# A Mamba layer and a gated feed-forward on eight cores: B and C rows spread by TensorE at the start, small norm operations on ScalarE, another placement of the stages

**Profiler page.** How to read it: one execution, slowest core, us unless ns; L and a number is a source line. 1 busy time by engine, 2 the same in 40 slices (tenths; PEclk the granted TensorE clock), 3 DMA queues, 4 the chain that set the end, 5 groups by cost and what they waited for, 6 DMA issues and landing times.

```text
span 539.1 us, 6135 instructions; the slowest of 8 cores (532.0 to 539.1 us)
## 1 busy us (share of the span) xinstructions
PE 452.7 (84%) x2136; PEld 316.9 (59%) x2136; DVE 481.6 (89%) x389; ACT 347.6 (64%) x499; POOL 419.8 (78%) x194
## 2 busy tenths in 40 slices
PE   5798566999999867699897988888878998969996
PEld 4254455577457744567446774647345785536885
DVE  4628999999889999999999899999999799999992
ACT  4468077698895655578986845668895844665600
POOL 1003688959989976857889898897989599999980
PEclk9877565888888999799997998899997799987887
DMA  7669600101388200101079500100269401000001
GB/s 191 199 182 295 226 1 0 39 1 40 114 244 262 84 20 20 39 1 40 1 221 287 194 21 20 41 0 1 64 204 272 162 21 59 1 0 0 1 1 39
DMA packets 17742, 48.64 MB, mean 90 GB/s; under 512 B 1776, under 2 KB 11440, under 8 KB 13744
## 3 DMA queue, kind: packets, MB, share of 16 engines
q1 hardware_dynamic: 17712, 48.26, 30.1%
HBM read 41.96 MB, written 6.29 MB: 89 GB/s over the span
## 4 chain that ended last, share of the span: by engine, by line
DVE 36%; PE 34%; issue 10%; ACT 9%; POOL 8%; DMA 1%; DVEq 1%; SPq 0%; ACTq 0%; POOLq 0%
DVE h L940 22%; PE yT L605 9%; PE general L501 9%; PE general L494 8%; POOL h L1009 6%; DVE drive L924 6%; DVE CPRE L856 3%; ACT decay L779 3%; POOL h L1024 2%; PE general L529 2%; ACT L632 2%; PE drive L494 1%; ACT decay_p L779 1%; DVE XN L847 1%; DVE YGT L899 1%
## 5 line engine op out<-in xcount | busy, mean ns | idle before, releaser
L1009 POOL TENSOR_TENSOR h<-h,BC 128x1024 f32<-128x1024 f32 x127 | 298.1, 2363 | 49.0 <-DVE h L940 47.5
L940 DVE TENSOR_TENSOR_SCAN h<-decay,drive 128x1024 f32<-128x1024 f32 x86 | 195.7, 2276 | 2.6 <-ACT decay L779 1.5
L605 PE MATMUL yT<-eye,h 128*128 128x128 f32 x1024 | 150.0, 300 | 32.2 <-POOL h L1009 16.3
L605 PEld LDWEIGHTS yT<-eye,h 128*128 128x128 f32 x1024 | 131.6, 155 | 67.7 <-issue 36.6
L924 DVE TENSOR_TENSOR drive<-du_p,BC 128x1024 f32<-128x1024 f32 x86 | 105.8, 1231 | 14.5 <-ACT du_p L737 7.2
L779 ACT ACTIVATE decay<-DELTA,negA 128x511 f32<-128x511 f32 x172 | 111.7, 709 | 1.5 <-DVE h L940 1.4
L940 DVE TENSOR_TENSOR_SCAN h<-decay_p,h 128x1024 f32<-128x1024 f32 x42 | 95.7, 2279 | 0.6 <-ACT decay_p L779 0.6
L779 ACT ACTIVATE decay_p<-DELTA,negA 128x511 f32<-128x511 f32 x84 | 54.4, 679 | 34.3 <-DVE h L940 34.2
L1024 POOL TENSOR_TENSOR h<-YGT,BC 128x1024 f32<-128x1024 f32 x24 | 56.7, 2361 | 7.8 <-PE yT L605 7.8
L494 PE MATMUL general<-XNT,W_g 128*128 128x512 f32 x96 | 52.3, 680 | 8.8 <-DVE XHT L906 7.1
L632 ACT ACT_TABLE_LOAD x44 | 56.5, 1283 | 1.5 <-PEq L1094 0.7
(11 more groups left out here) (91 smaller groups left out, 421.0 us busy)
## 6 DMA issues: line engine op xcount, KB each, us to landing
BC<-rows_out SPq DMA_DIRECT2D x31, 1024.0 KB, 7.5
rows_out<-xp_rows SPq DMA_DIRECT2D x4, 512.0 KB, 4.5
XHT<-out SPq DMA_DIRECT2D x4, 512.0 KB, 3.6
out<-XHT SPq DMA_DIRECT2D x8, 256.0 KB, 2.2
CPRE<-x SPq DMA_DIRECT2D x3, 512.0 KB, 10.6
out<-CPRE SPq DMA_DIRECT2D x3, 512.0 KB, 3.0
W_in<-w_in SPq DMA_DIRECT2D x2, 512.0 KB, 9.2
BC<-rows_out SPq DMA_DIRECT2D x2, 512.0 KB, 4.5
```

What stands on the lines that cost most here:

```text
L605: last = pe.matmul(yT[:, t * P:(t + 1) * P], h[:, (STEPS * b + s) % H_RING, j, t * P:(t + 1) * P], eye[:, :], is_transpose=True, start=(pa ...
L940: nc.vector.tensor_tensor_scan(h[:, g % H_RING, :, :].rearrange("p a b -> p (a b)"), decayed.rearrange("p a b -> p (a b)"), driven.rearran ...
L1009: nc.gpsimd.tensor_tensor(hs, hs, BC[:, n, 2:4, :], ALU.mult).then_inc(weighted, 1)
```

**Old kernel.**

| | before |
|---|---|
| device time, median of 3 (lowest, highest) | 538.54 us (537.59, 540.4) |
| profiled execution: its time, span of its slowest core | 541.17 us, 539.1 us |
| spans of the eight cores | 532.0 to 539.1 us |
| granted TensorE clock, mean of each core | 0.842 to 0.9 |
| VectorE / TensorE / GpSimd / ScalarE busy | 89% / 84% / 78% / 64% |
| chain that ended last | VectorE 36%, TensorE 34%, issue 10%, ScalarE 9%, GpSimd 8% |
| scan of one step (VectorE), x128 | 2276 ns |
| drive on VectorE, x86; weigh on GpSimd, x127 | 1231 ns; 2363 ns |
| one exponential of a decay (two in a step); a table load of ScalarE | 709 ns; 1283 ns |

**Computes.**

```python
xn = layernorm(x)                                  # no gain
def attn(u):                                       # second norm: gain and shift
    v = layernorm(u) * ln_g + ln_b
    xi, z = split(v @ W_in)                        # 256 -> 2 x 512
    xc = silu(causal_conv(xi, conv_w, 4 taps) + conv_b)
    dt_lo, Bm, Cm = split(xc @ W_xp, [16, 32])     # 512 -> 16 + 16 + 16
    delta = softplus(dt_lo @ W_dt + dt_bias)
    h_t = h_(t-1) * exp(delta_t * A) + (delta_t * xc_t) * B_t
    y_t = sum over 16 states of h_t * C_t
    return ((y + xc * D_skip) * silu(z)) @ W_out + u
ffn = (silu(xn @ Wg.T) * (xn @ Wu.T)) @ Wd.T       # int weights / 127, hidden 768
out = x + attn(xn) + ffn
```

**Modification.**

- First row, first two pairs: their B and C no longer come through DRAM. TensorE multiplies the 64 projected rows by a column of the identity, broadcast over 128, into `decay_p` (two rows in each of four `SPREAD` stages), and ScalarE copies that to `BC`. The first drive reads B from `decay_p` and delta x u from SBUF. `decay_p`'s zero columns are written after step 3.
- In every row, the store of the projected rows is cut in two, without the rows of delta, and each load waits only for its half.
- Rows two to four: epsilon (`VAR`), the sum's scale and the shifts (`NORM`), and the second norm (`XN2`) move from VectorE to ScalarE.
- The warming products of TensorE, once 12 on the identity, are 16 on a cleared tile, and run first. The identity is loaded after all of x. The first product of `XI` waits for one half of its input at a time, and the least recently closed bank is taken.
- `POOL_PAIRS` has 43 drives for GpSimd, before 42 (9, 11, 12, 11 in the rows; before 10, 10, 11, 11). All four plans are new.

```diff
-    ("STATS", 0): (None, None, -48.5, None), ("RSTD", 0): (None, None, None, -11.2),
-    ("NORM", 0): (None, None, -47.5, None), ("XN", 0): (None, None, -46.7, None),
-    ("SUM", 0): (None, -45.3, None, None), ("SUM", 1): (None, -43.8, None, None),
-    ("SUM", 2): (None, -38.9, None, None), ("SUM", 3): (None, -29.2, None, None), ("XN2", 0): (None, None, -48, None),
...
-    ("Z", 1): (-6.5, -0.7, None, None), ("Z", 2): (-0.9, 7.2, None, None), ("Z", 3): (7.5, 12.3, None, None),
-    ("XSILU", 0): (None, -22.1, None, None), ("ZSILU", 0): (None, 12.7, None, None),
-    ("XP", 0): (-25.7, None, None, None), ("XP", 1): (-25, -19.1, None, None), ("DT", 0): (-18.7, -13.4, None, None),
-    ("DT", 1): (-11.3, -13, None, None), ("DT", 2): (-11.3, -11.6, None, None), ("DT", 3): (-7.6, -5.5, None, None),
...
+    ("LN", 0): (-27.1, -10.15, None, None), ("LN", 1): (-21.8, 0.3, None, None),
+    ("LN2", 0): (-91.3, -57.2, None, None), ("LN2", 1): (-58.1, -56.2, None, None),
+    ("XI", 0): (-49.1, -52.2, -44.8, None), ("XI", 1): (-41.9, -38.9, -35.7, None),
+    ("XI", 2): (-41.7, -24.2, -34.7, None), ("XI", 3): (-35.8, -18.8, -25.9, None),
+    ("Z", 0): (-22.3, -2.75, None, None), ("Z", 1): (1.8, 5.8, None, None), ("Z", 2): (4.4, 8.5, None, None),
+    ("Z", 3): (6.7, 11.5, None, None), ("XSILU", 0): (None, -18.3, None, None),
+    ("ZSILU", 0): (None, 12.7, None, None), ("XP", 0): (-32.7, None, None, None),
+    ("XP", 1): (-30.7, -11.3, None, None), ("DT", 0): (-26.3, -6.7, None, None), ("DT", 1): (-21.8, 3.41, None, None),
+    ("DT", 2): (0.3, 3.71, None, None), ("DT", 3): (2.1, 6.7, None, None), ("XC3", 0): (None, -16.3, None, None),
...
+    ("INTS", 0): (None, None, -25.6, None), ("SPREAD", 0): (-22.7, -3.7, None, None),
+    ("SPREAD", 1): (-3.8, 0.9, None, None), ("SPREAD", 2): (0.3, 1.4, None, None),
+    ("SPREAD", 3): (0.6, 3.1, None, None),
...
-    ("STATS", 0): (None, None, -25.1, None), ("RSTD", 0): (None, None, None, -25.2),
-    ("NORM", 0): (None, None, -23.6, None), ("XN", 0): (None, -19.4, None, None),
-    ("SUM", 0): (None, -18.7, None, None), ("SUM", 1): (None, -18.7, None, None),
-    ("SUM", 2): (None, -18.7, None, None), ("SUM", 3): (None, -17.3, None, None),
-    ("XN2", 0): (None, None, -21.8, None), ("LN", 0): (-24, -19.2, None, None), ("LN", 1): (-23.7, -18.9, None, None),
...
+    ("STATS", 0): (None, None, -26, None), ("RSTD", 0): (None, None, None, -25.2),
+    ("NORM", 0): (None, -20.5, None, None), ("XN", 0): (None, -20.4, None, None),
+    ("SUM", 0): (None, -18.6, None, None), ("SUM", 1): (None, -18.1, None, None),
+    ("SUM", 2): (None, -17.9, None, None), ("SUM", 3): (None, -17.3, None, None),
+    ("XN2", 0): (None, -18.7, None, None), ("LN", 0): (-24.8, -19.2, None, None),
...
+    ("VAR", 0): (None, -23.1, None, None),
...
-WARM = 3
+WARM = 16
+EARLY = 2
+EDGE_STEP = 3
...
-                    bank = (spare if early and spare else closed).pop(0)
+                    bank = min(closed + (spare if early else []), key=lambda n: (last_closed[n], -n))
+                    (closed if bank < BANKS else spare).remove(bank)
...
-    [(), (1, 5, 7), (0, 3, 5), (0, 1, 3, 6)],
-    [(0, 2, 4), (4, 7), (1, 5), (2, 4, 6)],
-    [(3, 6), (2, 4, 6), (0, 1, 3, 7), (0, 4)],
-    [(0, 5, 6), (3, 6), (1, 3, 4, 6), (2, 6)],
+    [(7,), (6, 7), (0, 2, 4), (0, 3, 6)],
+    [(0, 2, 4), (1, 4, 7), (1, 5), (2, 4, 6)],
+    [(3, 6, 7), (2, 6), (0, 1, 3, 7), (0, 4, 6)],
+    [(1, 4, 6), (3, 6), (1, 3, 4, 6), (2, 7)],
...
-            return n % BC_SLOTS, 16 * (n // BC_SLOTS + 1)
+            return n % BC_SLOTS, 16 * (n // BC_SLOTS + (pair >= EARLY))
+
+        def wait_bc(eng, row, pair, part):
+
+            if row == 0 and pair < EARLY:
+                eng.wait_ge(spread_made, EARLY * part + pair + 1)
+            else:
+                n, arrivals = bc_slot(row, pair)
+                eng.wait_ge(bc_in[n], arrivals)
...
-                if t == 1:
-                    sp.dma_start(eye[:, :], ident).then_inc(eye_in, 16)
+            sp.dma_start(eye[:, :], ident).then_inc(eye_in, 16)
...
-                sp.dma_start(rows_out[row].rearrange("r j l -> j r l"),
-                             xp_rows[:, None, :].to_broadcast([GROUPS * GROUP, REPLICAS, L])).then_inc(rows_stored, 16)
-                sp.wait_ge(rows_stored, 16 * (row + 1))
+                for n in range(GROUPS):
+                    low, high = GROUP * n + R, GROUP * (n + 1)
+                    sp.dma_start(rows_out[row][:, low:high, :].rearrange("r j l -> j r l"),
+                                 xp_rows[low:high, None, :].to_broadcast([GROUP - R, REPLICAS, L])).then_inc(rows_stored[n], 16)
                 for pair in range(PAIRS):
                     n, _ = bc_slot(row, pair)
                     before = PAIRS * row + pair - BC_SLOTS
+                    if row == 0 and pair < EARLY:
+                        continue
+                    first = bc_row(pair)
+                    sp.wait_ge(rows_stored[first // GROUP], 16 * (row + 1))
                     if before >= 0:
 
                         sp.wait_ge(weighted, STEPS * (before // PAIRS) + (CT - 1) * PAIRS + before % PAIRS + 1)
-                    first = bc_row(pair)
-
-                    parts = ((0, 2, first_b_in), (2, 4, bc_in[n])) if row == pair == 0 else ((0, 4, bc_in[n]),)
-                    for low, high, arrived in parts:
-                        source = rows_out[row, :, first + low:first + high, :].rearrange("r j l -> r (j l)")
-                        sp.dma_start(BC[:, n, low:high, :].rearrange("p j l -> p (j l)"),
-                                     source[None, :, :].to_broadcast([P // REPLICAS, REPLICAS, (high - low) * L])
-                                     ).then_inc(arrived, 16)
+                    source = rows_out[row, :, first:first + 4, :].rearrange("r j l -> r (j l)")
+                    sp.dma_start(BC[:, n, :, :].rearrange("p j l -> p (j l)"),
+                                 source[None, :, :].to_broadcast([P // REPLICAS, REPLICAS, 4 * L])).then_inc(bc_in[n], 16)
...
-                        for j in range(KD):
-                            wait_drained(pe, "LN2", j, row)
-                    product(name, i, row, lambda c: W_in[:, c, i * P:(i + 1) * P], lambda c: XHT[:, c, :], KD)
+                    bank, done = open_bank(name, i, row)
+                    for c in range(KD):
+                        if i == 0:
+                            wait_drained(pe, "LN2", c, row)
+                        last = pe.matmul(bank[:, :], W_in[:, c, i * P:(i + 1) * P], XHT[:, c, :], start=(c == 0), stop=(c == KD - 1))
+                    last.then_inc(done, 1)
...
+                elif name == "SPREAD":
+
+                    part, pair = divmod(i, EARLY)
+                    wait_drained(pe, "XP", 0, row)
+                    if i:
+                        pe.wait_ge(spread_made, i)
+                    if i == 1:
+                        pe.wait_ge(drive_made, 1)
+                    for j in range(2):
+                        r = bc_row(pair) + 2 * part + j
+                        last = pe.matmul(decay_p[:, j, :], eye[0:GROUPS * GROUP, r:r + 1].to_broadcast([GROUPS * GROUP, P]),
+                                         xp_rows[:, :], start=True, stop=True)
+                    last.then_inc(spread_filled, 1)
                 elif name == "WARM":
 
+                    pe.wait_ge(warm_tile_made, 1)
                     for t in range(WARM):
-                        pe.matmul(yT[:, 0:P], eye[:, :], eye[:, :], start=True, stop=True)
+                        pe.matmul(yT[:, 0:P], DELTA[:, 0, 0:P], DELTA[:, 0, 0:P], start=True, stop=True)
 
             def add_step(b, s):
 
@@ -607,8 +642,9 @@
                                          stop=(pair == PAIRS - 1 and j == 1), skip_group_check=True)
                 last.then_inc(summed, 1)
 
-            pe.wait_ge(eye_in, 16)
             for f in pe_stages.get(-1, []):
+                if f == ("LN2", 0, 0):
+                    pe.wait_ge(eye_in, 16)
...
+                elif name == "VAR":
+
+                    act.wait_ge(moments_made, row + 1)
+                    nc.scalar.activation(norm_in[:, 0, :], moments[:, :, 1], ACT.Identity, bias=norm_bias[:, 0:1]).then_inc(norm_in_made, 1)
+                    nc.scalar.activation(norm_in[:, 1, :], moments[:, :, 1], ACT.Identity, bias=norm_bias[:, 1:2],
+                                         scale=1.0 + EPS).then_inc(norm_in_made, 1)
+                elif name == "NORM":
+
+                    act.wait_ge(rstd_made, 2 * row + 2)
+                    nc.scalar.activation(neg_rstd[:, :, :], rstd[:, :, :], ACT.Copy, scale=-1.0).then_inc(neg_rstd_made, 1)
+                    nc.scalar.activation(sum_scale[:, :], rstd[:, 0, :], ACT.Identity, bias=norm_bias[:, 2:3])
+                    act.wait_ge(neg_rstd_made, row)
+                    for t in range(TT):
```

(152 more changed lines are left out.)

57 lines of the change are left out of this document (5 added, 52 removed), and 69 rows, old and new, of tables (FIRST_PLAN, LAST_PLAN, SECOND_PLAN, THIRD_PLAN).

**Effect.** The edit saved 3.6% of the run time.

| | before | after |
|---|---|---|
| device time, median (lowest, highest) | 538.10 us (537.59, 540.40) | 520.57 us (516.21, 521.84) |
| ratio, with its 95% interval | | 0.9642 [0.9567, 0.9717] |
| profiled execution: time, span of its slowest core | 541.17, 539.1 us | 519.73, 517.7 us |
| first scan begins, median of the eight cores | 44.6 us | 35.2 us |
| first scan of a row to that of the next, rows one, two, three | 125.2, 125.0, 121.4 us | 127.3, 116.0, 117.7 us |

The last three lines are read from the starts of the 128 scans in the traces of all eight cores. One of the four runs of the changed kernel, 521.40 us, was in a slower state of the chip; it counts in the median and not in the ratio. The kernel became faster, by more than was forecast: by the ratio it is 19 us, where 10.5 were predicted.

The account below looks back on a forecast made before the run. Bounds: a serial chain ending on ScalarE behind TensorE's Z product before the first scan, mostly VectorE in the rows. 538.5 less 4 us (start) and 6.5 (rows) gives 528 us, range 520 to 536.5.

Parts of the forecast that it names:

- Rows, VectorE bounds them: In the rows: mostly VectorE is the bound, busy 111.67 us of 119 and 116.92 of 122, with TensorE close behind.
- Rows, the size of the relief: Rows: VectorE loses 14 us and gains a drive of 1.2, 5 us a row; not quite half counted, 6.5 us.
- Small operations: Rows, small norm operations leaving VectorE: some 3 us for the epsilon and about 2 for scales and shifts.
- The start: Ahead of the first scan: without the wait for DRAM it begins at 38 us, about 6 earlier; 4 us kept.
- The way to the other side: TensorE, with more products behind an earlier scan, bounds every row and takes back the start: 540 us; chance of slower 0.06.

**Why the prediction was right in its direction and wrong in its size.**

The prediction was 528 us, with a range of 520 to 536.5: 4 us kept from an earlier start, 6.5 from the rows. Measured were 520.57 us and a ratio of 0.9642, 19 us less than before; by the ratio that is 519 us, just below the range.

**The main cause is the norm operations that left VectorE,** the small ones (epsilon, the sum's scale, the shifts, four elements on a partition each) and the second norm's tiles. With these alone put back on VectorE, and all else of the change kept, the kernel took 539.77 us: all of the 19.2 us between it and the changed kernel. With them alone moved, and the rest of the kernel as before, it took 530.49 us (ratio 0.9811, 10 us).

**Rows, VectorE bounds them: right in the second, in part in the others.** The second row lost 7.8 us of VectorE's work and became 9.0 us shorter (median of the eight cores), the third lost 5.2 and became 3.7 shorter. In the third TensorE now stands beside VectorE, busy 113.33 and 112.70 of 117.70 us. In the first both count: it became longer with more for TensorE to do (119.09 us busy, before 103.48), and 6.0 us longer again with the norms put back on VectorE.

**Rows, the size of the relief: the step that failed.** The prediction had 14 us of VectorE removed in the norms and counted not quite half of the relief, 6.5 us. The second and third row alone became 12.7 us shorter, for 13.0 us less of VectorE: nearly all of it came back. The 14 us were near: in the kernel before the operations took 15.3. The share was what was wrong, and no one share holds. In the old order the norms moved alone gave rows one to three 8.5 us for these 15.3; in the new order, put back, they took 26.8 us of VectorE and made these rows 24.1 us longer.

What was missed is why these operations are so long. The profile before had it: 1013 ns on average for an epsilon of four elements, 791 for a tile that took 409 in the first row. They wait for GpSimd. With GpSimd's product with C cut to 4 of the 512 tokens they fell from 26.8 us to 7.7 in three rows, the tile from 830 ns to 407. So their cost is not their work but what they meet, and it moves with the placement: 15.3 us in the order before, 25.9 in the new order with pairs through DRAM. The Trainium skill says it in "SBUF — State Buffer", section "Who interferes with whom": VectorE in a mode with two ports, or with two inputs in SBUF beside a GpSimd operation that reads SBUF, and GpSimd exclude one another for a whole instruction. By that rule, the traces agree: an epsilon of 3.08 us ended at 187.50 us, GpSimd's operation at 187.47. In one point they do not: by the same section of the Trainium skill whoever issues first gets the ports, and this epsilon began at 184.42 us and still waited for the operation of GpSimd that began at 185.09.

**Small operations: under-priced.** The prediction gave 8.8 of its 14 us to the second norm and 5 to the small ones, which took 6.5 in the kernel before. In the new order they took 17.6 of the 26.8 us. With only the small ones put back the kernel took 530.39 us, and rows one to three 12.2 us more than in the changed kernel, half of what all norms put back cost them.

**The placement: not in the sum at all.** The prediction priced the new order only through what it moved behind the first scan. New placement and lead-in (the earlier warming and the order of work ahead of the first scan) alone, with norms on VectorE and the first pairs of B and C through DRAM, took 538.27 us (ratio 0.9998): it began 8.4 us sooner and gave that back in rows in which the norms cost 10.6 us more of VectorE. With norms on ScalarE the same placement and lead-in had a ratio of 0.9549, where the old order had 0.9811: 14 us, of which 8.5 were at the start. The two parts of the change are worth far more together (24 us) than the sum of each by itself (0 and 10), since the one removes the collisions that the other adds.

**The start: its size too small, its cause wrong.** The prediction let the first scan begin at 38 us, since B no longer had to pass through DRAM, and kept 4 us. It began at 35.2 us instead of 44.6, and of those 9.4 us the first row gave back 2.1, so 7.3 were kept. But the wait for DRAM was not what held the first scan: in the kernel before B had landed at 37.2 us, the drive waited for ScalarE until 41.09 and the scan for the decay until 43.80. And with the first two pairs sent through DRAM again the first scan of the changed kernel began at 35.7 us. What moved it is the new placement and lead-in, with which every kernel here began its first scan at 36.2 us or sooner (medians). The trace shows the projected rows ready at 25.7 us rather than 28.6, a gain that the prediction put at 0.5 us, and the delta tiles and the second Z product no longer ahead of the scan; no run took the two apart. Spreading B and C by TensorE only exchanged a wait for the transfer (B there at 35.1 us) for its own 2.4 us of products ahead of Z, which the prediction had at 1.3.

**The way to the other side: in part.** It was that TensorE, with more behind an earlier scan, takes the gain back. In the first row it did for 2.1 us. Without the spreading of B and C by TensorE, that engine was busy for 109.77 us there instead of 119.09 (slowest cores, both at a granted clock of 0.75), that row took 124.2 us instead of 127.3, the third 115.4 instead of 117.7, and the kernel 513.69 us instead of 520.57, by the ratios 5 us less. So this part of the change cost 5 to 7 us, though the intervals of the two ratios just overlap. The third row's share goes with its granted clock: 0.81 on all eight cores of the changed kernel, and 0.98 to 0.99 on six of the eight without the spreading, while the other two, at 0.82, took 117.3 and 116.9 us. That this clock is a consequence of the spreading was not tested.

**Left open:** the last row, which has no norm, went from 104.1 to 102.4 us, and had 101.7 or 101.8 in all kernels of the experiments; no run tells why. In the kernel before it took 101.7 us on the core that was granted 0.97 there, and 103.3 to 106.6 on the others, at 0.84 to 0.95.

**What to carry to other kernels.**

Where a tiny operation of VectorE has a mean of a microsecond and more beside a busy GpSimd, look at what GpSimd ran at its end: its price is that of GpSimd's operation, more than half of it came back here on moving it to ScalarE, and it changes with every new order, so a placement can't be judged before such operations are gone. Before a transfer is replaced by work of another engine, look whether the wait for it is the one that ends last, and what stands behind it in that engine's queue: the wait may only change its name.

**What the runs showed of the hardware.**

- An operation of VectorE that began while GpSimd ran went next in most cases, but not always: the epsilon issued at 184.42 us, in GpSimd's operation that ended at 185.17, waited out the following one as well, which began at 185.09, and lasted 3.08 us instead of 0.17. The `shifts` operation, with two inputs in SBUF and four elements, lasted up to 2.32 us against 0.15.
- Scans (2277 ns) and drives from PSUM (1230 ns) kept their length within 2% whatever GpSimd did beside them. ScalarE did the same small operations in 0.2 to 0.3 us each, and a tile of the norm in 0.59 us, beside a GpSimd as busy.
- TensorE's granted clock in the changed kernel was 0.50 (1.2 GHz) for 20.4 us from just after the start of the first scan, though TensorE was busy for 17.9 us of them (slowest core; 0.50 to 0.67 on the others). A delta product that took 1.33 us at 25.75 us took 2.07 at 37.89. The stretch behind it had 0.81:

```profile
36.60:57.00 20.40, 17.88 (x44) 9.48 (x42) 15.81 (x10) 14.58 (x21) 9.39 (x5) 0.50 0.70 248
57.00:80.80 23.80, 20.30 (x104) 14.43 (x102) 22.74 (x21) 20.58 (x37) 22.70 (x12) 0.81 0.00 1
```
